# One PSUM bank instead of two for the rank marks, four instead of three for ScalarE, and the row product ahead of the next chunk's marks

**Profiler page.** How to read it: one execution, slowest core, us unless ns; L and a number is a source line. 1 busy time by engine, 2 the same in 40 slices (tenths; PEclk the granted TensorE clock), 3 DMA queues, 4 the chain that set the end, 5 groups by cost and what they waited for, 6 DMA issues and landing times.

```text
span 7723.3 us, 117214 instructions
## 1 busy us (share of the span) xinstructions
PE 5201.3 (67%) x29424; PEld 3387.0 (44%) x29424; DVE 3927.0 (51%) x17836; ACT 2189.9 (28%) x5626; POOL 4501.4 (58%) x4643
## 2 busy tenths in 40 slices
PE   5546766677676767767677677767767677675757
PEld 3324444445344444544445344444444445353435
DVE  3653564545555454564545555454564545555222
ACT  2213223232232323223232232323223232231312
POOL 0176666466665656666566665656666566666770
PEclk6567777677777767777777777767777777787775
DMA  0022112121221212222121221212212121222220
GB/s 17 14 63 58 52 51 55 42 56 51 55 56 45 56 46 55 53 52 56 43 55 51 55 56 45 55 45 55 53 51 56 43 56 50 54 54 55 63 62 7
DMA packets 235475, 385.15 MB, mean 50 GB/s; under 512 B 92561, under 2 KB 159698, under 8 KB 234773
## 3 DMA queue, kind: packets, MB, share of 16 engines
q0 software_dynamic: 147456, 302.28, 15.4%
q1 hardware_dynamic: 83022, 72.79, 3.3%
q10 hardware_dynamic: 4296, 1.74, 0.1%
HBM read 374.95 MB, written 1.54 MB: 49 GB/s over the span
## 4 chain that ended last, share of the span: by engine, by line
PE 41%; DVE 27%; POOL 13%; issue 12%; ACT 3%; DMA 1%; DVEq 1%; ACTq 0%; POOLq 0%
POOL rows L446 13%; PE act_bank L643 4%; PE acc_bank L565 4%; PE act_bank L602 3%; PE dve_bank L662 3%; DVE Wt L1167 3%; PE act_bank L812 2%; PE dve_bank L824 2%; PE act_bank L690 2%; PE act_bank L653 2%; DVE top_at L1234 2%; PE act_bank L535 2%; PE dve_bank L785 2%; PE act_bank L536 2%; PE d_bank L545 2%
## 5 line engine op out<-in xcount | busy, mean ns | idle before, releaser
L446 POOL DMA_INDIRECT rows<-in_kv_table,index x4608 | 4489.5, 974 | 3040.9 <-PE act_bank L602 1496.6
L1167 DVE SCALAR_TENSOR_TENSOR Wt<-d_bank,expS 128x375 f32<-128x375 f32 x1024 | 557.3, 546 | 1245.1 <-PE d_bank L545 905.4
L565 PE MATMUL acc_bank<-Wt,table 128*128 128x375 f32 x2048 | 1063.1, 609 | 72.4 <-DVE Wt L1167 38.4
L1463 DVE TENSOR_REDUCE negmax<-act_bank 125x1 f32<-125x125 f32 (+2 forms) x768 | 316.4, 412 | 1383.6 <-PE act_bank L645 1358.1
L602 PE MATMUL act_bank<-rows,octet_w 128*32 128x128 f32 x9216 | 441.0, 343 | 806.6 <-DMA rows<-in_kv_table,index 744.0
L979 ACT ACTIVATE probs<-act_bank,negmax 125x125 f32<-125x125 f32 (+2 forms) x768 | 360.5, 469 | 1673.4 <-DVE negmax L1463 1570.5
L643 PE MATMUL act_bank<-QKT 64*125 64x125 f32 (+2 forms) x1536 | 659.8, 517 | 252.9 <-ACT probs L979 219.0
L602 PEld LDWEIGHTS act_bank<-rows,octet_w 128*32 128x32 f32 x9216 | 314.4, 135 | 947.9 <-issue 942.2
L892 ACT ACTIVATE expS<-act_bank 128x375 f32<-128x375 f32 x1024 | 492.7, 483 | 571.9 <-PE act_bank L536 564.3
L565 PEld LDWEIGHTS acc_bank<-Wt,table 128*128 128x128 f32 x2048 | 470.9, 247 | 198.0 <-issue 162.1
L643 PEld LDWEIGHTS act_bank<-QKT 64*125 64x125 f32 x1536 | 275.9, 225 | 635.9 <-issue 621.6
(11 more groups left out here) (280 smaller groups left out, 8053.1 us busy)
## 6 DMA issues: line engine op xcount, KB each, us to landing
rows<-in_kv_table,index POOLq DMA_INDIRECT x4608
table<-in_dense_table SPq DMA_DIRECT2D x516, 128.0 KB
xpad<-in_x SPq DMA_DIRECT2D x16, 187.5 KB, 3.3
out<-outb SPq DMA_DIRECT2D x16, 93.8 KB
W<-in_w ACTq DMA_DIRECT2D x2, 512.0 KB
Wq<-in_wq ACTq DMA_DIRECT2D x1, 128.0 KB
Wk<-in_wk ACTq DMA_DIRECT2D x1, 128.0 KB
Wv<-in_wv ACTq DMA_DIRECT2D x1, 128.0 KB
```

The lines of the kernel that those rows point to most:

```text
L446: pool.indirect_dma_start(rows[:, n % RING, k, :], None, kv_table, bass.IndirectOffsetOnAxis(index[:, tile, at:at + 1], 0)).then_inc(lande ...
L565: pe.matmul(acc_bank[:, 0:T], table[:, at["tab"], c % GROUP, :], Wt[:, c % W_RING, :], start=(l == 0), stop=(l == CHUNKS - 1)).then_inc(se ...
L1167: dve.scalar_tensor_tensor(Wt[:, c % W_RING, :], d_bank[c % D_BANKS][:, 0:T], TOPK + 0.5, expS[:, c % E_RING, :], ALU.is_gt, ALU.mult).the ...
```

**Old kernel.**

- median of 3 runs: 7723.55 us
- the profiled execution, its own time: 7725.06 us
- its span: 7723.3 us
- TensorE matmuls busy: 5201.3 us (67%)
- GpSimd busy: 4501.4 us (58%)
- VectorE busy: 3927.0 us (51%)
- ScalarE busy: 2189.9 us (28%)
- mean granted TensorE clock: 0.723
- chain of waits, by engine: PE 41%, DVE 27%, POOL 13%, issue 12%

**Computes.**

```python
q = (x @ Wq).reshape(b, n, HEADS, DIM) * DIM ** (-0.5)
kv_scores, indices = _pk(x, Wq_pk, pk_keys)     # top 16 of 64 x 64 key pairs for each head, softmax over the 16
ind = indices + offsets[None, None, :, None]
k = jnp.einsum('bnhk,bnhkd->bnhd', kv_scores, keys_table[ind])
v = jnp.einsum('bnhk,bnhkd->bnhd', kv_scores, values_table[ind])
```

**Modification.** Of the seven banks that are shared out, ScalarE's get four and the marks one. In a chunk TensorE's program now has the product of chunk `c` ahead of the marks of chunk `c + 1`. The waits in `chunk_marks` and `chunk_rows` are the same code; with one marks bank, the marks of chunk `c + 1` wait for the mask of chunk `c` instead of that of chunk `c - 1`.

```diff
-ACT_BANKS, DVE_BANKS, D_BANKS = 3, 2, 2
+ACT_BANKS, DVE_BANKS, D_BANKS = 4, 2, 1
...
                     head_scale(hd)
                 if c + 2 < STEPS:
                     chunk_scores(c + 2)
+                chunk_rows(c)
                 if c + 1 < STEPS:
                     chunk_marks(c + 1)
-                chunk_rows(c)
```

**After the run.** New time over old: 1.0243, so slower.

| | before | after |
|---|---|---|
| median of 4 runs | 7725.21 us | 7912.14 us (7895.27 to 7929.81) |
| ratio, with its 95% interval | | 1.0243 (1.022 to 1.0267) |
| span of the profiled execution | 7723.3 us | 7909.6 us |
| TensorE busy, and idle (span less busy) | 5201.3, 2522.0 us | 5305.8, 2603.8 us |

What follows compares the result with a forecast made beforehand. Between the units a serial TensorE-VectorE chain was taken to bound the kernel, inside them GpSimd's gathers. 7723 us plus 80 for later marks less 35 kept from bank waits gave 7768 us, range 7650 to 7840 us.

Steps and rivals of the forecast that it cites:

- The handovers between the units: Outside the attention units, about five handovers from marks to VectorE's mask per period, 1.0 us each over 16 periods: 80 us added.
- 440 us: The length of one steady period, within which about five handovers outside the units were counted.
- TensorE's time between the units was taken as unchanged: TensorE's total work is unchanged; between the units only the handover delays were added, with nothing there to absorb them.
- The units were given no cost for their own late marks: The 80 us added counted only handovers outside the attention units; inside them only a gain of 35 us was summed.
- GpSimd's gathers set the pace: In the units row gathers run without a break, 15.29 of 20 us; TensorE waits for rows, 744.0 us in all.
- Some 30 to 40 us were to be kept of the bank waits in the units: Fourth ScalarE bank shortens TensorE's bank waits; 30 to 40 us kept, mostly behind a stretch's last sum and in periods without gathers.
- The wait for rows: In the units, a TensorE that arrives earlier at a gathered sum waits longer for it; no size given for the growth.
- The one marks bank costs nothing of its own.: No cost from one marks bank, since the product ahead of the marks already waits for the mask that frees it.

**Why the direction was right and the size wrong.**

The main cause is that the row product now stands between the scores and the marks on TensorE, which works in order, and that VectorE's mask and the normalisations behind it wait for the marks. With this order alone, and the banks as before, the kernel took 1.022 of the time (1.0194 to 1.0247); with the banks alone it took 0.9996 (0.9985 to 1.0008). With the new order only in the slots between the attention units it was already 1.0213. And with the marks moved ahead of the scores, the opposite step, it took 0.9859. The section "Engine vs sequencer instructions" of "PSUM — Partial Sum Buffer" in the Trainium skill says that matmuls start and complete in program order, and that VectorE's queue is strictly first in, first out; for TensorE's order this trace agrees, for at the handover behind the convolution's small product the mask moved from 1.26 to 2.52 us after it, by the product's 1.25 us.

**The handovers between the units.** The prediction counted five handovers from the marks to VectorE's mask in a period, all outside the attention units (a unit is one head of one tile), at 1.0 us each. In each of 13 full periods one long stretch, of 179 us in the mean, reaches from the end of the second attention's units to the start of the first attention's units; "between the units" means these 13 stretches. One such stretch of the kernel before and one of the kernel with the new order alone have the same TensorE busy time (107.90 and 107.94 us, both at a granted clock of 0.72), and they differ by 5.8 us. That term held at an unchanged clock. (A period is 463 us long, not 440 us; the sum does not hang on it.)

**TensorE's time between the units was taken as unchanged: the clock was left out.** This is one step that failed. By the prediction's own 5.0 us the 13 full stretches between the units should have lost 65 us; the changed kernel lost 126.3 us there, 9.7 us in each. 62.6 us of it are busy time (1425.31 to 1487.94) for the same matmuls, while the granted clock fell from about 0.71 to about 0.68. The prediction held TensorE's work to be unchanged, which is right, and took its time to be unchanged with it. The longer busy time is nearly all the clock: with the busy time multiplied by the clock granted while TensorE was busy, the 13 stretches come to 1014.7 us before and 1017.0 us after, and to 1012 to 1021 us in every kernel here. In the four kernels in which the marks' place in these slots differs from the old one, the busy time went the same way as the delay: 109.6 us in the mean before, 105.9 us with the marks first, 113.0 us with the new order alone, 114.5 us in the changed kernel, 115.6 us with the new order only between the units. It did not go in proportion: the last three have the same order there, and with the new order only inside the units, where nothing differs between them, it was 108.2 us. What lowers the clock stays open. "What's actually happening", in "TensorE: Matmul & The Clock Gate" of the Trainium skill, says that TensorE's clock is gated by how busy the engine has lately been. The traces agree in direction only: TensorE's idle time in such a stretch rose from 69.4 to 74.3 us (179.07 less 109.64, 188.79 less 114.46) as the clock fell, and with the marks first it was 67.3 us at a higher clock. But with the new order alone it was 75.5 us, the most of all, and the busy time was shorter than in the changed kernel. That idle time itself lowered the clock was not tested by a run of its own.

**The units were given no cost for their own late marks.** This step failed too, and it is the larger miss: the unit stretches and the rest of the kernel together are 60 us longer after the change (85.6 less 25.6), and 56 us with the new order alone, where the prediction had 35 us of gain. It reckoned that GpSimd's gathers set the pace in the units and take up what happens to TensorE. They take up a large part: with the new order only inside the units, the wait for gathered rows fell by 136.3 us. But the kernel still took 1.0064 of the time (1.004 to 1.0089), some 45 to 50 us. There is a second serial path in the units that the prediction did not name: VectorE, held by the late marks, takes the row maximum later, ScalarE's exponential waits for it (1763.9 us in place of 1570.5 us), and TensorE's score products wait for the bank that the exponential reads (334.5 us in place of 219.0 us; both figures with the new order only inside the units). A part of the cost comes from outside as well: with the new order only between the units, the unit stretches were 43.1 us longer. How it divides between late marks, clock and gathers was not separated.

**Some 30 to 40 us were to be kept of the bank waits in the units.** This did not come about there. The fourth ScalarE bank lets the score product run ahead, and the wait moved: with the banks alone the idle time before the score products fell by 202.7 us and that before the transposes behind them rose by 200.2 us (51.2 to 251.4). Some of that is for the exponential that the transposes read (129.1 us in the changed kernel), and more of it is again for a bank, the one that ScalarE copies the last transposes out of (169.8 us). The wait for rows rose from 744.0 to 866.1 us, as forecast. The bank did gain in another place. With one marks bank and the old order, a fourth ScalarE bank took the kernel from 7766.6 to 7728.7 us, 38 us. That is about the size forecast, but by luck, for it stood in the short stretches between the first attention's units and the next second attention's, and the units were no shorter.

**"The one marks bank costs nothing of its own."** In the changed order that holds as far as the marks' row shows: it has no idle time. It does not hold in the old order, where one marks bank, with three banks for ScalarE, took 1.0048 of the time and made the marks wait 40.1 us; a fourth ScalarE bank just pays this back. In the new order the banks brought nothing measurable: the whole change took 7912.1 us and the order alone 7905.6 us, with intervals that overlap. In the short stretches the changed kernel is 42.0 us faster than the order alone (463.2 against 505.2), and in the 26 unit stretches it is 64.8 us slower (3240.55 against 3175.76).

With the terms as measured, 126 us between the units and 60 us in the rest, the span grows by the 186 us that it grew by.

**What to carry to other kernels.**

When an engine works in order and its product starts a serial chain on another engine, its place in the program is worth its delay times the handovers that nothing takes up, and here a lower clock came on top. So put what others wait for first: here the marks alone, moved ahead of two independent matmuls, gave 1.4%. Before counting on one more buffer, look at what the next instruction behind the wait needs; if it waits for the same engine, the wait may only move, as it did here. And when a stretch gets longer with TensorE idle in it, its matmuls may slow down too, as they did here; look for the granted clock in its rows.

**What the runs showed of the hardware.**

The same 643 or so matmul records between the units took from 105.9 to 115.6 us of busy time in the mean, at mean granted clocks from 0.735 down to 0.675, in kernels that differ in the order of three steps and the sharing of banks. Busy time times the clock granted in it stayed between 1012 and 1021 us over the 13 stretches. Single stretches of one kernel fall into a few lengths: in the changed kernel they take about 185, 190 or 193 us, with about 111, 116 and 116 us busy. And moving the marks earlier by two bf16 matmuls, 0.62 us at the handover shown, made the kernel 116 us faster (7734.18 less 7618.17); its TensorE busy time is 129.1 us lower than in the kernel before (5072.2 against 5201.3), so here all of the gain shows as a faster TensorE: its idle time over the whole span even rose, from 2522.0 to 2538.6 us (7610.8 less 5072.2).
